# Edge tables laid out by partition inside a group of 896 rows

**Profiler page.** The page is one execution under the profiler, slowest core; times in us unless marked ns, Lnnn a source line. Parts: engine busy times, 40 slices in busy tenths (PEclk is TensorE's granted clock), DMA queues, the critical chain, the costliest instruction groups (busy, mean ns, idle before and its releaser), DMA issues. The chain is left out here.

```text
span 4177.1 us, 68151 instructions
## 1 busy us (share of the span) xinstructions
PE 3246.7 (78%) x24692; PEld 2889.8 (69%) x24692; DVE 2798.2 (67%) x3563; ACT 2414.7 (58%) x3788; POOL 2384.7 (57%) x2125
## 2 busy tenths in 40 slices
PE   5968799958888686886869976787978878688552
PEld 5957677847777585775769966676657768577452
DVE  6968688847777574885855558687228867588431
ACT  0048699947777475874745633686447744487210
POOL 5772477735555236771246743774537742577376
PEclk9989999979999898998989989899989989899865
DMA  2352477645655484657958869563966569565541
GB/s 73 100 146 85 160 251 249 233 147 180 191 190 174 147 262 155 194 168 205 256 151 257 242 205 300 174 193 126 280 187 195 176 180 318 184 197 172 169 143 60
DMA packets 676512, 780.58 MB, mean 187 GB/s; under 512 B 73824, under 2 KB 529202, under 8 KB 676281
## 3 DMA queue, kind: packets, MB, share of 16 engines
q1 hardware_dynamic: 595320, 667.11, 49.7%
q0 software_dynamic: 62720, 101.20, 9.7%
q10 hardware_dynamic: 18240, 9.18, 0.7%
HBM read 467.64 MB, written 312.10 MB: 187 GB/s over the span
## 5 line engine op out<-in xcount | busy, mean ns | idle before, releaser
L1261 POOL DMA_INDIRECT ring<-level,idx_lvl x784 | 867.6, 1107 | 471.1 <-issue 331.2
L276 PEld LDWEIGHTS psum<-center,buf 128*128 128x128 f32 x5880 | 712.4, 198 | 207.3 <-DVE buf L404 101.3
L276 PE MATMUL psum<-center,buf 128*128 128x128 f32 x5880 | 753.6, 285 | 125.7 <-DVE buf L404 61.6
L267 PE MATMUL psum<-ident,buf 128*128 128x128 f32 x4312 | 588.9, 286 | 312.9 <-DVE buf L404 117.9
L410 DVE TENSOR_REDUCE small<-buf 128x7 f32<-128x896 f32 x560 | 601.2, 1082 | 326.4 <-ACT buf L343 290.1
L267 PEld LDWEIGHTS psum<-ident,buf 128*128 128x128 f32 x4312 | 500.0, 147 | 369.0 <-DVE buf L404 122.2
L371 ACT ACTIVATE buf<-psum,cols 128x896 f32<-128x896 f32 x560 | 594.3, 1097 | 143.5 <-PE psum L267 143.5
L404 DVE TENSOR_TENSOR buf<-psum,small 128x896 f32<-128x896 f32 x448 | 479.0, 1084 | 75.0 <-ACT small L363 73.9
L343 ACT ACTIVATE buf<-psum 128x896 f32<-128x896 f32 x420 | 384.3, 918 | 248.0 <-PE psum L276 246.2
L431 DVE SCALAR_TENSOR_TENSOR buf<-buf 128x896 f32<-128x896 f32 x252 | 272.7, 1091 | 136.8 <-ACT buf L371 136.0
L1880 DVE TENSOR_TENSOR buf<-psum,extra 128x896 f32<-128x896 f32 x168 | 182.5, 1087 | 257.0 <-PE psum L1755 144.2
(11 more groups left out here) (197 smaller groups left out, 6280.7 us busy)
## 6 DMA issues: line engine op xcount, KB each, us to landing
level<-buf SPq DMA_DIRECT2D x280, 448.0 KB, 3.8
extra<-sums SPq DMA_DIRECT2D x168, 448.0 KB
buf<-level SPq DMA_DIRECT2D x168, 448.0 KB
sums<-extra SPq DMA_DIRECT2D x140, 448.0 KB, 3.5
buf<-in_x_dram SPq DMA_DIRECT2D x112, 448.0 KB, 4.1
out_dram<-buf SPq DMA_DIRECT2D x112, 448.0 KB, 2.5
extra<-match SPq DMA_DIRECT2D x101, 448.0 KB, 5.0
ring<-match SPq DMA_DIRECT2D x39, 448.0 KB
```

The source lines that it names most:

```text
L267: mm = pe.transpose(ps(j)[:, t * P:(t + 1) * P], B(j, k)[:, t * P:(t + 1) * P], self.ident)
L276: mm = pe.matmul(ps(j)[:, at], B(j, k)[:, at], m, start=not bias, stop=not bias or last_of_bank(t))
L1261: pool.indirect_dma_start(out=rows[IN[j]][:, k * P:(k + 1) * P], out_offset=None, in_=table, in_offset=bass.IndirectOffsetOnAxis(ap=idx_lv ...
```

**Starting point.**

| | before |
|---|---|
| median of three runs | 4184.02 us |
| the profiled execution | 4178.78 us |
| its span | 4177.1 us |
| PE busy | 3246.7 us (78%) |
| DVE busy | 2798.2 us (67%) |
| ACT busy | 2414.7 us (58%) |
| POOL busy | 2384.7 us (57%) |
| DMA moved | 780.58 MB, mean 187 GB/s |
| DMA packets | 676,512, of which 529,202 are under 2 KB |

**Task.**

```python
x = _layernorm(x + _L0(x, edge_index, edge_weight, gamma, beta))   # two GCN layers: norm, segment sum, layernorm, elu
x = _layernorm(x + _L1(x, edge_attr, edge_index, ...))             # relu(x[src] W + attr V + x[dst] W + b), summed by dst
x = _layernorm(x + _L2(x, edge_index, ...))                        # two SAGE layers: x W_self + mean(x[src]) W_neigh + b
x = _layernorm(x + _L3(x, edge_index))                             # out[v] = sum x[u] / sqrt(deg u * deg v)
# every segment sum: jax.ops.segment_sum(msgs, dst, num_segments=100000), msgs = weight * x[src]
```

**Modification.** Inside a group, edge tile k, partition p lay in row k x 128 + p of the table; now it lies in row p x 7 + k. So a partition's seven rows are adjacent in DRAM, 3,584 bytes, in every load and store that goes through `edge_rows`: the stores of `src_x` and `dst_x`, the load of `src_x` at level 0 and of `dst_x` in the relational stage, and the loads and stores of the update stages, 476 transfers of 448 KB in all. The source chain reads and writes its rows in flat order, as before. The sums and matches were already by partition. The edge attributes and the gathered rows keep their form. The numbers in `idx_lvl` follow the new order, which takes more steps on DVE in the short block between the first part and level 0.

```diff
         def edge_rows(ap, g):
-            return ap[bass.ds(g * GW, GW), :].rearrange("(k p) d -> p k d", p=P)
+            return ap[bass.ds(g * GW, GW), :].rearrange("(p k) d -> p k d", p=P)
...
-                pool.iota(edge_no_i[:, :], [[P, ET]], base=0, channel_multiplier=1).then_inc(pool_done, 1)
+                pool.iota(edge_no_i.rearrange("p (g k) -> p g k", k=G), [[GW, NG], [1, G]], base=0, channel_multiplier=G).then_inc(pool_done, 1)
...
+            SEVENTH = 2 ** 16 // G + 1
+            at_i = ctx.enter_context(nc.sbuf_tensor("at_i", [P, 3, ET], I32))
+            at_f = ctx.enter_context(nc.sbuf_tensor("at_f", [P, 2, ET], F32))
...
-                dve.wait_ge(v, 5)
+                dve.tensor_copy(at_i[:, 0, :], first_src).then_inc(v, 1)
+                dve.wait_ge(v, 6)
                 dve.tensor_tensor(starts[:, :], starts[:, :], dstP[:, :], ALU.add).then_inc(v, 1)
+                dve.tensor_scalar(at_i[:, 1, :], at_i[:, 0, :], P - 1, None, ALU.bitwise_and).then_inc(v, 1)
+                dve.tensor_scalar(at_i[:, 2, :], at_i[:, 0, :], P.bit_length() - 1, None, ALU.logical_shift_right
+                                  ).then_inc(v, 1)
+                dve.wait_ge(v, 9)
+                dve.tensor_copy(idx_out[:, :], starts[:, :]).then_inc(v, 1)
+                dve.tensor_copy(at_f[:, :, :], at_i[:, 1:3, :]).then_inc(v, 1)
+                dve.wait_ge(v, 11)
+                dve.scalar_tensor_tensor(out=first_src, in0=at_f[:, 0, :], scalar=float(G), in1=at_f[:, 1, :],
+                                         op0=ALU.mult, op1=ALU.add).then_inc(v, 1)
+                dve.tensor_scalar(at_f[:, 1, :], at_f[:, 1, :], float(SEVENTH), None, ALU.mult).then_inc(v, 1)
+                dve.wait_ge(v, 13)
+                dve.tensor_copy(at_i[:, 0, :], at_f[:, 1, :]).then_inc(v, 1)
+                dve.wait_ge(v, 14)
+                dve.tensor_scalar(at_i[:, 0, :], at_i[:, 0, :], 16, None, ALU.logical_shift_right).then_inc(v, 1)
+                dve.wait_ge(v, 15)
+                dve.tensor_copy(at_f[:, 0, :], at_i[:, 0, :]).then_inc(v, 1)
+                dve.wait_ge(v, 16)
+                dve.scalar_tensor_tensor(out=first_src, in0=at_f[:, 0, :], scalar=float(GW - G), in1=first_src,
+                                         op0=ALU.mult, op1=ALU.add).then_inc(v, 1)
+                dve.wait_ge(v, 17)
                 dve.tensor_tensor(first_src, first_src, edge_no[:, :], ALU.subtract).then_inc(v, 1)
...
```

More of the change, by code:

```diff
@@ L1085, in gnn_kernel @@
             v, a = sem("wt_dve"), sem("wt_act")
+            SEVENTH = 2 ** 16 // G + 1
+            assert all(t * SEVENTH >> 16 == t // G and t * SEVENTH < 2 ** 24 for t in range(ET))
+            at_i = ctx.enter_context(nc.sbuf_tensor("at_i", [P, 3, ET], I32))
+            at_f = ctx.enter_context(nc.sbuf_tensor("at_f", [P, 2, ET], F32))
             block = ctx.enter_context(nc.Block())
@@ L1100, in _ @@
+                dve.wait_ge(v, 17)
                 dve.tensor_tensor(first_src, first_src, edge_no[:, :], ALU.subtract).then_inc(v, 1)
-                dve.wait_ge(v, 7)
-                dve.tensor_copy(idx_out[:, :], starts[:, :]).then_inc(v, 1)
+                dve.wait_ge(v, 18)
                 dve.tensor_tensor(first_src, first_src, tmp[:, 2, :], ALU.mult).then_inc(v, 1)
-                dve.wait_ge(v, 9)
+                dve.wait_ge(v, 19)
                 dve.tensor_tensor(first_src, first_src, edge_no[:, :], ALU.add).then_inc(v, 1)
-                dve.wait_ge(v, 10)
+                dve.wait_ge(v, 20)
```

**Forecast.** DMA engines were taken to bound update levels 2 to 4 (PE nearly as much at level 3), GpSimd's scatters the last stage. Sum: -28 - 19 - 5 - 10 + 4 = -58 us, giving 4,126 us, between 4,080 and 4,170.

**After the run.** About level: a run takes 0.31% less time than it did.

Over 20 executions each, the median went from 4180.77 to 4167.35 us: 13.4 us less, a ratio of 0.9969 with a 95% interval of 0.9961 to 0.9977. The change is faster, by 0.3%, but that is about a quarter of the 58 us that were forecast.

What follows compares the result with a forecast made beforehand.

Steps and rivals of the forecast that it cites:

- A transfer of 448 KB in 128 pieces instead of 896 costs 0.48 us less: Each table transfer: 1.26 us instead of 1.74, from about 158 ns per large piece and 31 ns per small one.
- The count of 451,000 small pieces in the queue: Queue 1: some 451,000 small pieces taking 13,900 us, subtracted to price its 122,000 large ones at about 158 ns.
- Level 2 gains 19 us: Level 2's update: DMA share 0.95 bounds it; 56 transfers save 27 us of DMA time, about 19 reach the end.
- Level 4 gains 28 us before TensorE holds it: Level 4's update: 84 transfers save 40 us of DMA time, about 28 gained before PE, busy 140 of 180, holds it.
- Level 3 gains 5 us, as TensorE holds it: Level 3's update: PE, busy 134.68 of 140 us, bounds it nearly as much as DMA, so about 5 us gained.
- Levels 0 and 1 and the relational stage give 10 us, as loads are shared with compute that is not waiting long: These three stages together: some 10 us gained, loads being shared with compute that is not waiting long.
- The index steps cost 4 us: Index block: ten more 128x196 steps on DVE, each 0.25 us and a wait, add about 4 us.
- The gathers and the scatters give nothing: Gather stages and the last stage's 196 scatters: no gain; the scatters stay as they are.
- the strongest way to a slower kernel: 980 gathers each 0.1 us longer and updates bound by chains of waits: about 4,230 us; slower had chance 0.07.
- The other half: Second condition of the slower case: the updates turn out bound by their chains of waits.

**Why it came to 13 us and not to 58.**

The main cause: the change saved 176 us of the DMA engines' time over the kernel, and only in one of six update stages, level 4's, did these engines alone hold the pace, and there only in the second half, where TensorE waited for a load in 15 groups. That stage fell from 180.9 to 164.9 us. With only its 84 transfers changed, the kernel before became 0.25% faster (interval 0.13 to 0.38%), with the same 165.1 us for the stage; with all others changed and that stage left, the kernel was 0.13% slower (0.03 to 0.23%). By stage lengths, minus 16 there and plus 3 for the index steps make the 13 us. The medians of these two runs, minus 10 and plus 5, make only 5 less; their intervals (5 to 16, and 1 to 10) just leave room for the 13, so the division rests on the stage lengths. Those repeat: 180.9 us in all three kernels with small pieces at level 4, 164.9 to 166.7 in three with large ones.

Point by point, as the prediction had it:

- **A transfer of 448 KB in 128 pieces instead of 896 costs 0.48 us less.** The direction was right, the size near: 0.39 us over SyncE's queue. At level 4 it was just so (the engines' time in the stage, share times length, fell from 183 to 142 us, 41 where 40 were forecast); at level 2 it was 0.30 us (131 to 114 us, 17 where 27 were forecast). The count of 451,000 small pieces in the queue was too high (435,130), which changes the price little. The Trainium skill, "DMA: Bandwidth & Descriptors", section "Specifications", gives 512 bytes as the least transfer for full line rate. This case differs: at level 4, full of such pieces, the engines moved 317 to 325 GB/s while TensorE waited for them, and 371 to 379 with pieces of 3,584 bytes. The measurement decides.
- **Level 2 gains 19 us.** This is the step that failed worst: it gained nothing (133.7 and 135.8 us). The prediction read VectorE as busy 116 of 150 us, and so took the DMA share of 0.95 for the bound. The 150 us had 16 us of the next stage in them, and the filling of the slots and the last store; the stage itself took 133.7 us, with VectorE busy for 113.1. In the middle VectorE was busy 29.94 of 30 us, before as after. The DMA engines were at their limit too: with half of one VectorE step left out, the stage fell by 2.0 us with small pieces and by 8.6 with large ones. Two limits met there, and the change lifted one.
- **Level 4 gains 28 us before TensorE holds it.** The mechanism was right, the size mis-judged in the same way. The forecast left 152 us for the stage, 12 more than TensorE's 140 busy us. With large pieces TensorE still stood idle for 26.6 us, 23 of them while the four slots filled and drained (the first 16 and the last 19 us). It came to 16 us of gain. With 41 us of TensorE's work left out as well, the stage fell by only 3 more: VectorE, with its wait for a ScalarE step in each group, then needed 4.84 us for a group, where the stage had taken 4.97. With a ninth of the stage's bytes left out it fell by 0.3 us, so the DMA engines did not hold it any longer.
- **Level 3 gains 5 us, as TensorE holds it.** It gave 1.3. TensorE's 30.00 busy us of 30 in the middle leave no gap in either trace; no run here took TensorE's work away from this stage.
- **Levels 0 and 1 and the relational stage give 10 us, as loads are shared with compute that is not waiting long.** They gave 0.2, 1.1 and -0.6. In levels 0 and 1 no engine is full in the middle (TensorE 26 of 30 and 34 of 40 us, DMA share 0.9), and SyncE's queue waited for compute before the loads of 21 to 24 of the 28 groups; which chain holds them was not tried.
- **The index steps cost 4 us.** From the block's first step on VectorE to its last it was 5.0 us before and 8.2 after: 3.2. The first part ahead of it has some 3 us more in the profiled execution of after, but it also varies in kernels where it is unchanged: the first load of level 0 came at 903.0, 905.0 and 913.9 us.
- **The gathers and the scatters give nothing, and the strongest way to a slower kernel: gathers of rows that lie 3,584 bytes apart take longer, and the updates are held by their chains of waits.** The scatter stage kept its length (280.4 and 281.6 us). Nothing of slower gathers was seen. Each of 784 gather instructions took 1094 ns on average against 1107, and the stages with gathers stayed within their spread. The other half was nearer the truth: in five of the six update stages something else than the transfers, or beside them, held the pace.

The Trainium skill, "Perfetto Trace Analysis", section "Identifying the Most-Contended Engine", warns that occupancy misleads for the 16 DMA engines. The trace agrees: their share was 1.08 at level 2, where another engine had no gap, and 1.10 at level 4, where they alone set the pace.

**What to carry to other kernels.**

Cut a stage into its filling, its middle and its drain before asking what bounds it: an engine that is busy for 77% of a stretch (here VectorE in level 2's update) may be without a gap in the middle, and then a saving elsewhere gives nothing. What faster transfers bring ends where the next full engine stands, and that is read from the same rows: the busy time of the next engine plus the filling and draining. Ask the waits, and not the rate, which engine it is: with 384 to 386 GB/s and a share of 1.02 level 4's update still waited for VectorE and not for a load. A layout that makes pieces larger is still worth having where a second limit stands beside the first, since a later cut of compute may only pay once the transfers have room (here 8.6 us instead of 2.0).

**What the runs showed of the hardware.**

Pieces of 512 bytes against pieces of 3,584, same bytes, DRAM to and from on-chip memory in one mix. With the small ones the 16 DMA engines moved 313 to 333 GB/s in the middle of levels 2 and 4, with SyncE's issues held up, and at level 4 from 3470 us on with TensorE waiting for loads. With the large ones they reached 371 to 386 GB/s at level 4, and 377 at level 2 with half of one VectorE step left out, without either sign, so where their limit lies with large pieces is not shown. Their share in the profile reads 1.05 to 1.11 in the first case and up to 1.03 in the second, where compute held the stage, so a share of 1 alone does not show that the engines hold the pace.

When they do, the issuing instruction shows it: 59 of SyncE's 169 issues in level 4's update took over 1 us with small pieces, up to 2.76 us, and one of 169 with large ones, where the median is 0.35 us.
